# A pair-interaction kernel: sums in batches of three, three and two units, x_lo two products later, K split further ahead

## The chip, the cores and the metric

The kernel runs on one core of one Trainium2 chip. The metric is the device time of one execution in microseconds (us). Before the change three timed runs gave 866.42, 866.48 and 867.35, so the median is 866.48.

## The reference, cut to what matters

Each of 2048 rows looks up one 64-wide vector in each of 32 tables. Each of the 496 pairs of fields gives one number, a bilinear form with its own 64 x 64 matrix; these numbers, with 16 dense features, go through a three-layer network.

```python
e = jnp.stack([tbl_0[ids[:, 0]], ..., tbl_31[ids[:, 31]]], axis=1)      # 2048 x 32 x 64
row, col = np.triu_indices(32, k=1)                                     # 496 pairs
z = jnp.einsum('bni,oni,bno->bn', e[:, row], kernel, e[:, col])         # 2048 x 496
h = jnp.concatenate([z, dense_ctx], axis=1)                             # 2048 x 512
h = jnp.maximum(h @ W_top1 + b_top1, 0.0)
h = jnp.maximum(h @ W_top2 + b_top2, 0.0)
y = h @ W_top3
```

## The kernel before, in words

The batch is cut into 8 chunks of 256 rows (CHUNKS). In a chunk the fields are taken four at a time, which the code calls a four (q = 0 to 7), and the pair work is cut into 64 items, so g, the number of an item over the whole run, goes from 0 to 511. The engines each run a list that is written out by hand in order of g, and wait for one another by semaphores.

For a four, POOL gathers eight pieces (`landing`, 4 slots, L299), PE transposes them (`transpose_four`, L316), and ACT copies the result twice: to `xt` (L416, which must wait until the last chunk's products have read the place) and, rounded, to `x_hi` (L421). VectorE (DVE in the profile) makes the rest, `x_lo = xt - x_hi` (`split_four`, L495), in 3 slots. The matrices K are treated in the same way at the start: 16 loads of 512 KB on SP's queue (`load_k`, L239), `k_hi` on ACT (L408), `k_lo` on DVE (`split_k`, L489). The function `fours_at(g)` says which four stands behind item g, for PE, ACT and DVE alike.

For an item, `contract(g)` on PE makes 12 matmuls (hi x hi, lo x hi and hi x lo) into one of **three** slots of `t_ps` (T_SLOTS). It waits until the product of item g - 3 is done (L324). `multiply(g)` on DVE multiplies the slot with the factors (L518, 128 x 1024) into one of 9 slots of `product`. Two items are a unit; `sum_unit(u)` on PE (L345) adds a unit's products over the partitions into `z_ps`, with 8 matmuls. Sixteen units fill a block, which ACT copies out (L427). `units_at(g)` says which units are summed behind `contract(g)`: before, two units behind each fourth item (g = 2 modulo 4). In this text a **round** is what PE does from the first contraction behind a sum to the first contraction behind the next sum: a burst of contractions, the sum, and the transposes if a four stands there. All rounds before have bursts of four.

In the last chunk DVE also splits five pieces of the network's operands (`split_piece`, L523, behind items 50, 53, 56, 59 and 62 of the chunk), and the network follows on PE (L371 to L400).

Of the kernel before, what the change touches and what calls it, by code (L numbers as in the profile page):

```python
# [42 lines left out]
TOTAL = CHUNKS * N_ITEMS  # L43
# [3 lines left out]
UNITS_PER_BLOCK = UNITS // BLOCKS  # L47
ITEMS_PER_BLOCK = 2 * UNITS_PER_BLOCK
# [44 lines left out]

SUM_EVERY, SUM_AT = 4, 2


FOUR_AT = (-10, -6, -2, 2, 10, 18, 30, 42)
FIRST_FOUR_AT = (-1, -1, 3, 7, 14, 22, 30, 42)  # L100


K_BEFORE_FOUR = (4, 8, 12, 16)


PIECE_ITEMS = (48, 51, 54, 57, 60)
# [2 lines left out]
def fours_at(g):  # L109
    return [(c, q) for c in range(CHUNKS) for q in range(FOURS)  # L110
            if g == c * N_ITEMS + FOUR_AT[q] and c or g == FIRST_FOUR_AT[q] and not c]


def units_at(g):

    if g % SUM_EVERY != SUM_AT:
        return ()
    return [u for u in ((g - 6) // 2, (g - 4) // 2) if u >= 0]


def block_at(g):

    n, rest = divmod(g - SUM_AT, ITEMS_PER_BLOCK)
    return n - 1 if rest == 0 and n > 0 else None


def build(nc, ids, dense_t, tables, kern, w1, b1, w2, b2, w3, out):
# [3 lines left out]
    with ctx:  # L131
# [68 lines left out]
        k_split_done = sem("k_split_done")  # L200
# [24 lines left out]
        def k_part(tensors, n):  # L225
            return tensors[8 * n // K_STEPS][:, 8 * n % K_STEPS:8 * n % K_STEPS + 8, :]
# [9 lines left out]
        @block.sync  # L236
        def _(sp):
            def load_k(n):
                sp.dma_start(k_part(k_raw, n),  # L239
                             kern[n].rearrange("p (s o) -> p s o", o=P)).then_inc(k_loaded[n], 16)  # L240

            def finish_block(c, b):
                w, part = divmod(c, 2)
                n = c * BLOCKS + b
                sp.wait_ge(z_copied, n + 1)
                sp.dma_start(z_dram[w, 2 * b:2 * b + 2, :, part * CHUNK:(part + 1) * CHUNK].rearrange("s p n -> p s n"),
                             z_stage[:]).then_inc(z_stored, 16)
                sp.wait_ge(z_stored, (n + 1) * 16)
                if part:
                    for n, (rows, row) in enumerate(DENSE_ROWS):  # L250
                        if rows // 2 == b:
                            sp.dma_start(z_dram[w, rows, row:row + 1, :], dense_t[n:n + 1, w * WIDE:(w + 1) * WIDE])\
                              .then_inc(dense_stored, 16)

            def load_z(w):
                sp.wait_ge(dense_stored, 16 * DENSE * (w + 1))
                sp.dma_start(z_raw[:, w], z_dram[w].rearrange("b p n -> p b n")).then_inc(z_loaded[w], 16)

            rows = ids.rearrange("(t p) f -> p t f", p=P)
            sp.dma_start(ids_sb[:, :TILES, :], rows[:, :TILES, :]).then_inc(ids_loaded[0], 16)  # L260
            for n in range(K_PARTS):
                load_k(n)
                if n == 3:
                    sp.dma_start(ids_sb[:, TILES:, :], rows[:, TILES:, :]).then_inc(ids_loaded[1], 16)
            sp.dma_start(b1_sb[:], b1.rearrange("(p m) -> p m", p=P)).then_inc(small_loaded, 16)
            sp.dma_start(b2_sb[:], b2.rearrange("(p m) -> p m", p=P)).then_inc(small_loaded, 16)
            sp.dma_start(w3_sb[:], w3.rearrange("(p m) -> p m", p=P)).then_inc(small_loaded, 16)
            for c in range(CHUNKS):
                for b in range(BLOCKS):
                    finish_block(c, b)  # L270
                    if c == CHUNKS - 1 and b == 0:
                        sp.wait_ge(t_done, c * N_ITEMS + mlp_items)
                        sp.dma_start(w1_raw[:], w1.rearrange("(k p) n -> p k n", p=P)).then_inc(w_loaded, 16)
                        sp.dma_start(w2_raw[:], w2.rearrange("(k p) n -> p k n", p=P)).then_inc(w_loaded, 16)
                        for w in range(WIDES - 1):
                            load_z(w)
            load_z(WIDES - 1)
            sp.wait_ge(y_made, WIDES)
            sp.dma_start(out.rearrange("(c n) o -> c (n o)", c=WIDES), y_sb[0:97:32, :]).then_inc(y_stored, 16)
            sp.wait_ge(y_stored, 16)  # L280
# [24 lines left out]
        def _(pe):  # L305
# [46 lines left out]
            for g in range(TOTAL):  # L352
# [2 lines left out]
                    sum_unit(u)  # L355
                for c, q in fours_at(g):
                    transpose_four(c, q)
            for u in range(units_at(TOTAL - SUM_EVERY + SUM_AT)[-1] + 1, TOTAL // 2):
                sum_unit(u)

            pe.wait_ge(small_loaded, 48)
# [43 lines left out]
        def _(act):  # L405
# [35 lines left out]
            for g in range(-1, TOTAL):  # L441
                for c, q in fours_at(g):
                    while c == 0 and q < len(K_BEFORE_FOUR) and done < K_BEFORE_FOUR[q]:
                        round_k(done)
# [35 lines left out]
        @block.vector  # L480
        def _(dve):
            dve.memset(selector[:], 0.0).then_inc(selector_zeroed, 1)
            dve.wait_ge(selector_zeroed, 1)
            dve.memset(selector[0:D, 30:31], 1.0).then_inc(constants, 1)
            dve.memset(selector[D:P, 31:32], 1.0).then_inc(constants, 1)

            def split_k(n):
                dve.wait_ge(k_rounded, n + 1)
                dve.tensor_tensor(k_part(k_lo, n), k_part(k_raw, n), k_part(k_hi, n).bitcast(F32), op=ALU.subtract)\  # L489
                   .then_inc(k_split_done, 1)  # L490

            def split_four(c, q):
                n = c * FOURS + q
                dve.wait_ge(hi_made, n + 1)
                dve.tensor_tensor(x_lo[:, n % X_SLOTS], xt[:, 2 * q:2 * q + 2, :], x_hi[:, n % X_SLOTS].bitcast(F32),  # L495
                                  op=ALU.subtract).then_inc(lo_made, 1)

            def factor(j):

                (kind, m, k), (_, _, k2) = ITEMS[j]  # L500
                if kind == "own":
                    return xt[:, m - 1:m + 3, :].rearrange("p (s a) n -> p a s n", a=2)
                if k == k2:
                    return xt[:, k:k + 1, :].broadcast_to([P, 4, CHUNK])
                return xt[:, k:k + 4, :].rearrange("p (o s a) n -> p o s a n", o=1, a=2)[:, :, :, 0, :]\
                    .broadcast_to([P, 2, 2, CHUNK])

            def multiply(g):
                dve.wait_ge(t_done, g + 1)
                if g >= PRODUCT_SLOTS:  # L510
                    dve.wait_ge(summed, (g - PRODUCT_SLOTS) // 2 + 1)
                x = factor(g % N_ITEMS)
                out, t = product[:, g % PRODUCT_SLOTS], t_ps[:, g % T_SLOTS]
                if len(x.shape) == 4:
                    out = out.rearrange("p (a s) n -> p a s n", a=2)
                else:
                    t = t.rearrange("p a s n -> p (a s) n")
                dve.tensor_tensor(out, t, x, op=ALU.mult).then_inc(products_done, 1)  # L518

            def split_piece(n):  # L520
                dve.wait_ge(mlp_hi_made, n + 1)
                raw, hi, lo = mlp_pieces[n]
                dve.tensor_tensor(lo, raw, hi.bitcast(F32), op=ALU.subtract).then_inc(mlp_lo_made, 1)  # L523

            done = 0
            for g in range(-1, TOTAL):
                if g >= 0:
                    multiply(g)
                for c, q in fours_at(g):
                    while c == 0 and q < len(K_BEFORE_FOUR) and done < K_BEFORE_FOUR[q]:  # L530
                        split_k(done)
                        done += 1
                    split_four(c, q)
                if g - 2 - (CHUNKS - 1) * N_ITEMS in PIECE_ITEMS:
                    split_piece(PIECE_ITEMS.index(g - 2 - (CHUNKS - 1) * N_ITEMS))

            def hidden1(c):
                for m in range(H1 // P):
                    dve.wait_ge(h1_hi_made, c * 4 + m + 1)
                    dve.tensor_tensor(h1_lo[:, c % 2, m, :], h1_raw[:, c % 2, m, :], h1_hi[:, c % 2, m, :].bitcast(F32), op=ALU.subtract)\  # L540
                       .then_inc(h1_lo_made, 1)

            split_piece(len(PIECE_ITEMS))
            for c in range(WIDES):
                hidden1(c)
                if c + 2 < WIDES:
                    split_piece(len(PIECE_ITEMS) + c + 1)

            dve.wait_ge(l3_done, 1)
            for c in range(WIDES):  # L550
                dve.tensor_copy(y_sb[32 * c:32 * c + 1, :], z_ps[32 * c:32 * c + 1, :]).then_inc(y_made, 1)
# [51 lines left out]
```

## Time and profile before

| what | value |
|---|---|
| median of three runs | 866.48 us |
| the profiled execution, its own time | 866.17 us |
| its span on the core | 864.4 us |
| PE busy (matmuls) | 767.7 us, 89% |
| DVE busy | 675.5 us, 78% |
| POOL busy | 500.2 us, 58% |
| ACT busy | 132.8 us, 15% |
| granted TensorE clock, mean of the span | 0.992 |

Two lines of the page show the span in 40 slices of 21.6 us each. A digit is tenths; PEclk is the clock granted to TensorE, with 9 for nearly all of full speed.

```profile
PE   0368998999899999999899989999899999998997
...
PEclk9979999999999999999999999999999999999999
```

The first three slices are the start, in which PE waits for gathers and for x_lo. From the fifth on the pattern of a chunk repeats, and the last four are the network. A PE that counts as busy can still be held up, since matmuls are pipelined and their ends are modelled; the distances between starts say more than the busy share.

### The profile page before, as it was taken

The page shows a single profiled execution, that of the slowest core. Times are in us where ns is not written, and L with a number is a line of the kernel's source. Part 1 is how long each engine was busy: PE and PEld are TensorE (multiplying, and loading weights), DVE is VectorE, ACT ScalarE, POOL GpSimd, SP SyncE. Part 2 cuts the span into 40 slices and gives each one's busy share as a digit, 9 for nine tenths or more (in the row PEclk, how much of TensorE's full clock was granted, in tenths as well). Part 3 has the DMA queues.
Part 4 walks back from the last instruction along what each step waited for, and adds up shares of the span by engine and source line. Part 5 has one row for each costly group of instructions (what it writes and reads, how often), then busy time and mean ns, then how long its engine had stood idle before and what let it go on. Part 6 is the DMA issues. An engine that isn't in the chain of part 4 may idle for free.

```text
span 864.4 us, 19729 instructions
## 1 busy us (share of the span) xinstructions
PE 767.7 (89%) x8752; PEld 522.6 (60%) x8752; DVE 675.5 (78%) x623; ACT 132.8 (15%) x209; POOL 500.2 (58%) x518
## 2 busy tenths in 40 slices
PE   0368998999899999999899989999899999998997
PEld 0246665666566666666666666666566656665885
DVE  2668888888888887888788878887888888897221
ACT  3511011100111011010110020001101111022542
POOL 7877777776677557755777377755775573000000
PEclk9979999999999999999999999999999999999999
DMA  9311111111011101110111011110111010060100
GB/s 319 123 24 28 39 27 39 28 39 27 22 42 27 33 19 41 27 34 20 40 27 39 15 26 40 27 35 20 41 27 33 20 39 15 14 221 14 49 0 1
DMA packets 30861, 36.83 MB, mean 43 GB/s; under 512 B 13364, under 2 KB 17972, under 8 KB 30776
## 3 DMA queue, kind: packets, MB, share of 16 engines
q0 software_dynamic: 16384, 16.81, 9.1%
q1 hardware_dynamic: 14392, 18.76, 6.4%
q8 instruction: 69, 1.13, 0.5%
q14 instruction: 16, 0.13, 0.0%
HBM read 31.33 MB, written 4.33 MB: 41 GB/s over the span
## 4 chain that ended last, share of the span: by engine, by line
PE 71%; DVE 12%; issue 8%; ACT 5%; POOL 2%; DMA 1%; DVEq 0%; ACTq 0%
PE t_ps L334 33%; PE z_ps L345 27%; DVE product L518 10%; PE x_ps L316 4%; ACT x_hi L421 4%; POOL landing L299 2%; PE t_ps L371 2%; PE t_ps L372 2%; PE t_ps L373 2%; DVE k_lo L489 1%; ACT xt L416 1%; PE t_ps L385 1%; PE t_ps L387 1%; PE t_ps L386 1%; DVE x_lo L495 1%
## 5 line engine op out<-in xcount | busy, mean ns | idle before, releaser
L299 POOL DMA_INDIRECT landing<-tbl,ids_sb x512 | 499.5, 976 | 221.5 <-issue 152.1
L518 DVE TENSOR_TENSOR product<-t_ps,xt 128x1024 f32<-128x1024 f32 x512 | 591.8, 1217 | 36.3 <-PE t_ps L334 35.6
L334 PE MATMUL t_ps<-x_hi,k_hi 64*128 64x256 f32 x2048 | 319.5, 308 | 59.6 <-DVE product L518 43.8
L334 PE MATMUL t_ps<-x_hi,k_lo 64*128 64x256 f32 x2048 | 292.4, 281 | 0.0
L334 PE MATMUL t_ps<-x_lo,k_hi 64*128 64x256 f32 x2048 | 292.1, 281 | 0.0
L334 PEld LDWEIGHTS t_ps<-x_hi,k_hi 64*128 64x128 f32 x2048 | 197.4, 189 | 145.5 <-DVE product L518 122.2
L345 PE MATMUL z_ps<-product,selector 128*32 128x512 f32 x2048 | 246.5, 598 | 2.1 <-DVE product L518 2.1
L334 PEld LDWEIGHTS t_ps<-x_hi,k_lo 64*128 64x128 f32 x2048 | 198.3, 189 | 0.0
L334 PEld LDWEIGHTS t_ps<-x_lo,k_hi 64*128 64x128 f32 x2048 | 198.0, 189 | 0.0
L416 ACT ACTIVATE xt<-x_ps 128x512 f32<-128x512 f32 x64 | 38.3, 599 | 617.0 <-PE x_ps L316 617.0
L495 DVE TENSOR_TENSOR x_lo<-xt,x_hi 128x512 fp32r<-128x512 f32 x64 | 44.3, 693 | 90.6 <-ACT x_hi L421 90.6
L345 PEld LDWEIGHTS z_ps<-product,selector 128*32 128x32 f32 x2048 | 53.4, 109 | 96.2 <-DVE product L518 40.1
L316 PEld LDWEIGHTS x_ps<-identity,landing 128*128 128x128 f32 x256 | 27.4, 143 | 80.2 <-issue 69.7
L316 PE MATMUL x_ps<-identity,landing 128*128 128x128 f32 x256 | 42.9, 291 | 29.1 <-DMA landing<-tbl,ids_sb 29.1
L421 ACT ACTIVATE x_hi<-x_ps 128x512 fp32r<-128x512 f32 x64 | 37.9, 592 | 2.2 <-PE t_ps L334 2.2
L540 DVE TENSOR_TENSOR h_lo<-h_raw,h_hi 128x512 fp32r<-128x512 f32 x16 | 11.1, 691 | 29.6 <-ACT h_hi L463 29.6
L371 PE MATMUL t_ps<-z_hi,w_hi 128*128 128x512 f32 x64 | 25.0, 391 | 0.0
L372 PE MATMUL t_ps<-z_lo,w_hi 128*128 128x512 f32 x64 | 24.9, 389 | 0.0
L373 PE MATMUL t_ps<-z_hi,w_lo 128*128 128x512 f32 x64 | 24.9, 389 | 0.0
L489 DVE TENSOR_TENSOR k_lo<-k_raw,k_hi 128x1024 fp32r<-128x1024 f32 x16 | 18.8, 1221 | 7.0 <-ACT k_hi L408 6.9
L427 ACT ACTIVATE z_stage<-z_ps 128x512 f32<-128x512 f32 x16 | 9.7, 603 | 59.4 <-PE z_ps L345 59.4
L523 DVE TENSOR_TENSOR z_lo<-z_raw,z_hi 128x2048 fp32r<-128x2048 f32 (+1 forms) x5 | 9.3, 1865 | 10.6 <-ACT z_hi L438 10.6
(29 smaller groups left out, 155.7 us busy)
## 6 DMA issues: line engine op xcount, KB each, us to landing
k_raw<-kern SPq DMA_DIRECT2D x16, 512.0 KB, 8.9
landing<-tbl,ids_sb POOLq DMA_INDIRECT x512, 2.4
z_scratch<-z_stage SPq DMA_DIRECT2D x16, 256.0 KB
z_raw<-z_scratch SPq DMA_DIRECT2D x4, 1024.0 KB, 10.4
z_scratch<-dense_t SPq DMA_DIRECT2D x64, 2.0 KB
w_raw<-w SPq DMA_DIRECT2D x1, 1024.0 KB, 5.6
w_raw<-w SPq DMA_DIRECT2D x1, 512.0 KB, 6.5
ids_sb<-ids SPq DMA_DIRECT2D x1, 224.0 KB, 8.5
```

The source lines that it names most:

```text
L299: pool.indirect_dma_start(out=landing[:, n % LANDING, t, a, :], out_offset=None, in_=tables[f][:, :], in_offset=bass.IndirectOffsetOnAxis( ...
L316: last = pe.transpose(x_ps[:, a, t * P:(t + 1) * P], landing[:, n % LANDING, t, 2 * a:2 * a + 2].rearrange("p a d -> p (a d)"), identity[:])
L334: last = pe.matmul(t_ps[:, g % T_SLOTS, group, half, :], k[(2 * j + half) // K_STEPS][rows, (2 * j + half) % K_STEPS, :], x[rows, (c * FOU ...
L345: last = pe.matmul(z_ps[32 * i:32 * i + 32, :], selector[:, 30 - 2 * r:62 - 2 * r], product[:, g % PRODUCT_SLOTS, 2 * group:2 * group + 2, ...
L371: pe.matmul(bank, w1_hi[:, k, out_cols], z_hi[:, c % 2, k, :], start=(k == 0), stop=False)
L372: pe.matmul(bank, w1_hi[:, k, out_cols], z_lo[:, c, k, :], start=False, stop=False)
L373: last = pe.matmul(bank, w1_lo[:, k, out_cols], z_hi[:, c % 2, k, :], start=False, stop=(k == Z_ROWS - 1))
L416: act.activation(xt[:, 2 * q:2 * q + 2, :], x_ps[:], ACT.Copy)
L421: act.activation(x_hi[:, n % X_SLOTS], x_ps[:], ACT.Copy).then_inc(hi_made, 1)
L489: dve.tensor_tensor(k_part(k_lo, n), k_part(k_raw, n), k_part(k_hi, n).bitcast(F32), op=ALU.subtract)\
L495: dve.tensor_tensor(x_lo[:, n % X_SLOTS], xt[:, 2 * q:2 * q + 2, :], x_hi[:, n % X_SLOTS].bitcast(F32), op=ALU.subtract).then_inc(lo_made, 1)
L518: dve.tensor_tensor(out, t, x, op=ALU.mult).then_inc(products_done, 1)
```

## The change

The diff, cut to its core:

```diff
-SUM_EVERY, SUM_AT = 4, 2
-FOUR_AT = (-10, -6, -2, 2, 10, 18, 30, 42)
+BATCHES = (range(0, 3), range(3, 6), range(6, 8), range(8, 11), range(11, 14), range(14, 16))
+FOUR_AT = (-14, -8, -2, 2, 8, 18, 30, 40)
 FIRST_FOUR_AT = (-1, -1, 3, 7, 14, 22, 30, 42)
-K_BEFORE_FOUR = (4, 8, 12, 16)
+K_BEFORE_FOUR = (6, 12, 16)
+K_AHEAD = 4
+LO_BEHIND = 2
...
 def units_at(g):
-    if g % SUM_EVERY != SUM_AT:
-        return ()
-    return [u for u in ((g - 6) // 2, (g - 4) // 2) if u >= 0]
+    n, rest = divmod(g - 4, ITEMS_PER_BLOCK)
+    return [n * UNITS_PER_BLOCK + u for batch in BATCHES if n >= 0 and rest == 2 * batch[-1] for u in batch]
...
             def load_k(n):
+                if n >= K_AHEAD:
+                    sp.wait_ge(k_split_done, n - K_AHEAD + 1)
...
                 for c, q in fours_at(g):
-                    while c == 0 and q < len(K_BEFORE_FOUR) and done < K_BEFORE_FOUR[q]:
-                        split_k(done)
-                        done += 1
-                    split_four(c, q)
+                    if c == 0:
+                        while q < len(K_BEFORE_FOUR) and done < K_BEFORE_FOUR[q]:
+                            split_k(done)
+                            done += 1
+                        split_four(c, q)
+                for c, q in fours_at(g - LO_BEHIND):
+                    if c:
+                        split_four(c, q)
```

Four things change. Sums now stand behind items 8, 14, 18, 24, 30 and 34 of each 32 (that is, g - 4 is twice the last unit of the batch), with 3, 3, 2, 3, 3 and 2 units. The fours of a chunk stand behind items -14, -8, -2, 2, 8, 18, 30 and 40 of it, each right behind a sum; those of chunk 0 keep their places. From chunk 1 on x_lo stands two products later on DVE. And the 16 K splits stand ahead of the first three fours (6, 6 and 4) where they stood ahead of the first four (4 each), while a K load from the fifth on waits for a split four places ahead. No instruction of PE, DVE, ACT or POOL is added or dropped.

On PE, in chunk 1 to 7, this is a round before, from the end of one sum to the end of the next; between the first item's rows and the next sum stand 24 rows of contractions, each three of them half an item (t_ps is the contraction's result, x_ps the transposes', z_ps the sum):

```order
L345 MATMUL z_ps<-product,selector 32x512 x8
L316 MATMUL x_ps<-identity,landing 128x128 x4
L334 MATMUL t_ps<-x_hi,k_hi 128x256 x2
L334 MATMUL t_ps<-x_hi,k_lo 128x256 x2
L334 MATMUL t_ps<-x_lo,k_hi 128x256 x2
...
L345 MATMUL z_ps<-product,selector 32x512 x8
```

And this is a round of the changed kernel with a batch of three; here the rows between the sums are 36:

```order
L351 MATMUL z_ps<-product,selector 32x512 x12
L322 MATMUL x_ps<-identity,landing 128x128 x4
L340 MATMUL t_ps<-x_hi,k_hi 128x256 x2
L340 MATMUL t_ps<-x_hi,k_lo 128x256 x2
L340 MATMUL t_ps<-x_lo,k_hi 128x256 x2
...
L351 MATMUL z_ps<-product,selector 32x512 x12
```

A burst has six contractions where it had four, and its sum 12 matmuls where it had 8; every third round stays at four and 8.

On DVE, the start before (k_lo is a K split, product a product, x_lo a four's split):

```order
L489 TENSOR_TENSOR k_lo<-k_raw,k_hi 128x1024 x4
L495 TENSOR_TENSOR x_lo<-xt,x_hi 128x512
L489 TENSOR_TENSOR k_lo<-k_raw,k_hi 128x1024 x4
L495 TENSOR_TENSOR x_lo<-xt,x_hi 128x512
L518 TENSOR_TENSOR product<-t_ps,xt 128x1024 x4
L489 TENSOR_TENSOR k_lo<-k_raw,k_hi 128x1024 x4
L495 TENSOR_TENSOR x_lo<-xt,x_hi 128x512
L518 TENSOR_TENSOR product<-t_ps,xt 128x1024 x4
L489 TENSOR_TENSOR k_lo<-k_raw,k_hi 128x1024 x4
L495 TENSOR_TENSOR x_lo<-xt,x_hi 128x512
```

And now:

```order
L495 TENSOR_TENSOR k_lo<-k_raw,k_hi 128x1024 x6
L501 TENSOR_TENSOR x_lo<-xt,x_hi 128x512
L495 TENSOR_TENSOR k_lo<-k_raw,k_hi 128x1024 x6
L501 TENSOR_TENSOR x_lo<-xt,x_hi 128x512
L524 TENSOR_TENSOR product<-t_ps,xt 128x1024 x4
L495 TENSOR_TENSOR k_lo<-k_raw,k_hi 128x1024 x4
L501 TENSOR_TENSOR x_lo<-xt,x_hi 128x512
L524 TENSOR_TENSOR product<-t_ps,xt 128x1024 x4
L501 TENSOR_TENSOR x_lo<-xt,x_hi 128x512
```

Four splits moved from ahead of the fourth x_lo to ahead of the first two.

## Rows read from the trace of the kernel before

**Rows 1.** The page, busy engines and costliest groups (columns: busy, mean ns, idle before).
```profile
PE 767.7 (89%) x8752; PEld 522.6 (60%) x8752; DVE 675.5 (78%) x623; ACT 132.8 (15%) x209; POOL 500.2 (58%) x518
...
L518 DVE TENSOR_TENSOR product<-t_ps,xt 128x1024 f32<-128x1024 f32 x512 | 591.8, 1217 | 36.3 <-PE t_ps L334 35.6
```

**Rows 2.** The waits: who waited for whom, total us, times, longest.
```profile
PEld t_ps L334 <- DVE product L518: 122.2, 189, 1.3
DVE x_lo L495 <- ACT x_hi L421: 90.6, 62, 8.9
```

**Rows 3.** Timeline of PE, a round without transposes (start, length, what, idle before).
```profile
453.09 0.39 PE L334 MATMUL t_ps<-x_hi,k_hi 64*128 64x256 f32 x2
...
453.90 0.28 PE L334 MATMUL t_ps<-x_hi,k_hi 64*128 64x256 f32 x2
...
455.39 0.39 PE L334 MATMUL t_ps<-x_hi,k_hi 64*128 64x256 f32 x2
...
456.30 1.92 PE L345 MATMUL z_ps<-product,selector 128*32 128x512 f32 x16
458.15 0.39 PE L334 MATMUL t_ps<-x_hi,k_hi 64*128 64x256 f32 x2
```

**Rows 4.** Timeline of DVE, rounds with and without x_lo.
```profile
405.62 0.69 DVE L495 TENSOR_TENSOR x_lo<-xt,x_hi 128x512 fp32r<-128x512 f32 x1 [1.24 <-ACT x_hi L421]
406.22 4.61 DVE L518 TENSOR_TENSOR product<-t_ps,xt 128x1024 f32<-128x1024 f32 x4
...
418.95 0.69 DVE L495 TENSOR_TENSOR x_lo<-xt,x_hi 128x512 fp32r<-128x512 f32 x1 [1.66 <-ACT x_hi L421]
...
454.11 4.62 DVE L518 TENSOR_TENSOR product<-t_ps,xt 128x1024 f32<-128x1024 f32 x4 [0.44 <-PE t_ps L334]
```

**Rows 5.** Timeline of PE and its weight loads, a round behind transposes.
```profile
402.40 0.13 PEld L345 LDWEIGHTS z_ps<-product,selector 128*32 128x32 f32 x4 [0.30 <-DVE product L518]
402.83 0.13 PEld L345 LDWEIGHTS z_ps<-product,selector 128*32 128x32 f32 x4 [0.30 <-issue]
403.80 0.42 PEld L316 LDWEIGHTS x_ps<-identity,landing 128*128 128x128 f32 x4 [0.84 <-issue]
...
404.39 0.19 PEld L334 LDWEIGHTS t_ps<-x_hi,k_hi 64*128 64x128 f32 x2 [0.17 <-DVE product L518]
...
407.50 0.19 PEld L334 LDWEIGHTS t_ps<-x_hi,k_hi 64*128 64x128 f32 x2 [0.90 <-DVE product L518]
...
410.26 0.42 PEld L316 LDWEIGHTS x_ps<-identity,landing 128*128 128x128 f32 x4 [0.84 <-issue]
```

**Rows 6.** Timeline of DVE, the last chunk.
```profile
696.65 0.69 DVE L495 TENSOR_TENSOR x_lo<-xt,x_hi 128x512 fp32r<-128x512 f32 x1 [1.66 <-ACT x_hi L421]
...
770.62 3.48 DVE L518 TENSOR_TENSOR product<-t_ps,xt 128x1024 f32<-128x1024 f32 x3
...
775.15 3.48 DVE L518 TENSOR_TENSOR product<-t_ps,xt 128x1024 f32<-128x1024 f32 x3
```

**Rows 7.** Timeline of PE, the start.
```profile
48.74 1.93 PE L345 MATMUL z_ps<-product,selector 128*32 128x512 f32 x16
...
51.50 0.65 PE L316 MATMUL x_ps<-identity,landing 128*128 128x128 f32 x4
58.12 0.58 PE L334 MATMUL t_ps<-x_hi,k_hi 64*128 64x256 f32 x2 [5.97 <-DVE x_lo L495]
```

**Rows 8.** Timeline of DVE, the start.
```profile
22.66 4.63 DVE L489 TENSOR_TENSOR k_lo<-k_raw,k_hi 128x1024 fp32r<-128x1024 f32 x4 [0.25 <-ACT k_hi L408]
...
52.76 4.62 DVE L489 TENSOR_TENSOR k_lo<-k_raw,k_hi 128x1024 fp32r<-128x1024 f32 x4
```

**Rows 9.** Timeline of POOL, the start: one gather each.
```profile
25.01 1.96 POOL L299 DMA_INDIRECT landing<-tbl,ids_sb  x1 [0.30 <-issue]
27.28 0.94 POOL L299 DMA_INDIRECT landing<-tbl,ids_sb  x1 [0.30 <-issue]
```

**Rows 10.** The page, DMA issues (last column: us from issue to landing).
```profile
k_raw<-kern SPq DMA_DIRECT2D x16, 512.0 KB, 8.9
```

More of the change, by code:

```diff
@@ L114, in units_at @@
 def units_at(g):
-    if g % SUM_EVERY != SUM_AT:
-        return ()
-    return [u for u in ((g - 6) // 2, (g - 4) // 2) if u >= 0]
+    n, rest = divmod(g - 4, ITEMS_PER_BLOCK)
+    return [n * UNITS_PER_BLOCK + u for batch in BATCHES if n >= 0 and rest == 2 * batch[-1] for u in batch]
 def block_at(g):
-    n, rest = divmod(g - SUM_AT, ITEMS_PER_BLOCK)
-    return n - 1 if rest == 0 and n > 0 else None
+    units = units_at(g)
+    return units[-1] // UNITS_PER_BLOCK if units and units[-1] % UNITS_PER_BLOCK == UNITS_PER_BLOCK - 1 else None
 def build(nc, ids, dense_t, tables, kern, w1, b1, w2, b2, w3, out):
@@ L357, in _ @@
                     transpose_four(c, q)
-            for u in range(units_at(TOTAL - SUM_EVERY + SUM_AT)[-1] + 1, TOTAL // 2):
+            for u in range(max(u for g in range(TOTAL) for u in units_at(g)) + 1, TOTAL // 2):
                 sum_unit(u)
```

## The prediction

> **What bounds the kernel now.** I read the page first, then the waits, then the timelines of PE and DVE over single rounds, and last the start. The page shows PE busy for 767.7 of 864.4 us and DVE for 675.5 [rows 1]; PE sets the pace and DVE is second. The waits show what holds PE: its weight loads for contractions wait 122.2 us in 189 places for products, and DVE's x_lo waits 90.6 us for ACT's x_hi [rows 2]. The two are one story, which the timelines tell.
>
> A round without transposes [rows 3]: PE starts a burst at 453.09, the second item at 453.90 (0.81 for an item that restarts), the fourth at 455.39, the sum at 456.30, and the next burst at 458.15. A round is 5.06 us. DVE starts its first product 1.02 us behind the burst's start, at 454.11; a product takes 1.22, and the next starts every 1.13 ((4.62 - 1.22) / 3) [rows 4]. The first one ends at 455.33, and the fourth contraction starts 0.06 later: it waits for its slot, the third item back. So a burst of four just fits what three slots allow.
>
> A round behind transposes [rows 5]: transposes at 403.80, first contraction 0.59 later, next transposes at 410.26, so 6.46 a round. Of that 5.06 is the plain round and 0.59 the transposes; the other 0.81 is a stall. DVE has x_lo first in its order, waits 1.24 for ACT, and does the first product only at 406.22 [rows 4]; it ends at 407.44, and the fourth contraction starts at 407.50 with an idle time of 0.90 ahead of it. That is the rule of three slots again.
>
> A chunk: the x_lo with the wait of 1.66 stands once in each, at 418.95 and at 696.65 [rows 4, 6], three chunks apart, so a chunk takes 92.57. Sixteen plain rounds are 80.9, eight transposes 4.7, and the remaining 6.9 are stalls of x_lo (0.86 for each of the eight).
>
> **Term 1, batches of three.** I lay out a burst of six from its start at 0 with the same numbers. Products end at 2.24, 3.37 and 4.51. The fourth contraction starts at 2.30, as before. The fifth needs the second product: 3.43, where it could have begun at 3.11. The sixth needs the third: 4.57. It ends 0.81 later, and the sum begins 0.10 behind it (before: 455.39 + 0.81 to 456.30), at 5.47. Half a unit of a sum takes 0.43 [rows 5], so a unit takes 0.86; three take 2.58, and 0.14 for the switch back (before: 1.85 for two units) makes 2.72. The round is 8.19 for six items. Of 16 items, two rounds of six and one of four take 2 x 8.19 + 5.06 = 21.44, where four rounds took 20.24: +1.20. One switch in four is saved (some 0.3 with its restart), but each burst of six stalls twice for a slot. A chunk has four such groups: **+4.8 us a chunk.** DVE cannot cover it: its sixth product starts at 1.02 + 5 x 1.13 = 6.67 and ends at 7.9, ahead of the next burst at 8.19; it then stands idle until 9.21.
>
> **Term 2, x_lo two products later.** The old stall goes, ahead of chunks 1 to 7: **-6.9 a chunk.** ACT's x_hi is done while DVE does two products. But x_lo takes 0.61 of DVE (405.62 to 406.22) between the second and the third product, and the third is what the sixth contraction waits for. Behind six of the eight fours of a chunk stands a burst of six (those at -14, -8, 2, 8, 18 and 40), behind two a burst of four, in which the third product holds nobody. So 6 x 0.61 = 3.7 comes back. The four at -14 costs some 0.2 more: xt may only be overwritten when item 51's product is done (`last_factor` of q = 0), which is the first of that burst, and from there ACT needs some 1.1 us, about one product, until x_lo can start. With 0.1 for small overhangs: **+4.0.** Transposes stay at 4.7 a chunk; they were behind sums and are so now.
>
> A chunk goes from 92.57 by +4.8 - 6.9 + 4.0 to about 94.4, and six chunks (1 to 6) give **+11**.
>
> **Term 3, the last chunk.** Its first 48 items have three groups of 16 (+3.6) and five fours: 5 x 0.86 = 4.3 goes and 4 x 0.61 + 0.1 = 2.5 comes, +1.8. In the last 16 items DVE was the bound, with 4.53 us for three products and a piece [rows 6], and it does the same work; I put 0 there. **+1.8.**
>
> **Term 4, chunk 0 from item 8 on.** Seven bursts of six cost 0.60 each, +4.2. The four fours of chunk 0 keep their x_lo at once and so their stall; of the three that stand there for chunk 1, the stalls fall from 2.6 to 1.4. Two fours (behind items 22 and 42) now stand inside a burst, with an extra switch, some +0.3. **+3.3.**
>
> **Term 5, the start.** Before, contraction 8 starts at 58.12, after 5.97 idle, for x_lo [rows 7]; ahead of that x_lo DVE did four K splits in 4.62 from 52.76 [rows 8]. Those go, so up to 4.5 is won. Three things take it back. First, four more splits stand ahead of x_lo of the first two fours, beside POOL's gathers: four splits in 22.66 to 27.29 [rows 8] stretch gathers from 0.94 to 1.96 [rows 9], two in that stretch by 1.0 each, so some 0.5 a split and 2.0 for four. The first rounds are bound by the gathers. Second, the two units that stood in the wait behind item 6, from 48.74 [rows 7], are now summed behind item 8, outside any wait: 1.86. Third, that sum falls where the matmuls still show the lower clock: the first one at 58.12 is 0.58 long [rows 7], against 0.39 in a warm burst [rows 3]; I put 0.6. Together -4.5 + 2.0 + 1.9 + 0.6 = **0**.
>
> The K loads' new wait (SP; behind it stand only later K loads and three small ones that the network needs) I price at nothing. The cover is that K parts are used two microseconds or more after they can be there: load n goes out when split n - 4 is done. The row shows 8.9 us from issue to landing [rows 10], with up to 16 in the queue. If a load took so long now, the last splits ahead of the second x_lo would be late and the start would slip by some 4.3. With -4.5 at the other end (no price on POOL, the sum hidden), term 5 runs from -4.5 to +5.
>
> On POOL's price the Trainium skill says more ("SBUF — State Buffer", the section "SBUF: two separate sides"): VectorE and GpSimd share a pair of ports as an exclusive lock, and descriptors for a gather are not written while VectorE holds it. This trace agrees in kind, and not in full: during four splits in a row two gathers still got through. By a full lock the four splits would cost 4.6 in place of 2.0, and the total would be 2.6 higher, inside the range.
>
> **The sum.** +11 + 1.8 + 3.3 + 0 = +16 (rounded down from 16.1). Against the profiled execution's own time, 866.17 (its span is 864.4; the rest lies around it), that gives 882; the median of the runs is 0.3 higher, which changes nothing. The forecast is 881.9.
>
> **The rivals.**
> *The bursts of six run without a stall* (chance 0.05). If PE were not bound by slots, or DVE caught up, term 1 would be a saving of one switch in four (-1 a chunk) and x_lo would be hidden whole: -7.9 in each of six chunks, -5 in the last (five fours) and -3 in chunk 0 (three), so 811. It decides as soon as fifth contractions start without a wait. Against it: fourth contractions start 0.06 behind the first product's end in both kinds of round [rows 3, 4, 5], T_SLOTS stays 3, and a fifth contraction has nothing but the second product to wait for.
> *The batches cost what I say and x_lo costs nothing* (0.03): +4.8 - 6.9 + 0.3 = -1.8 in each of six chunks, -0.6 in the last, +1.9 in chunk 0: 857. It would need slack on DVE inside a burst of six; there is none by the layout above.
> *The start goes worse* (0.11): K loads at 8.9 us or gathers held for whole splits, 886 to 888.
> *The start goes better* (0.08): -4.5, 877.
> *The clock falls* (0.03): each burst of six holds two waits, 0.3 each, and the granted level could drop to 1.2 GHz for stretches. Against it, the full level held over rounds with 0.90 idle, and restarted contractions are 0.39 long in them too [rows 3, 5]. If a tenth of the pair work (some 750 us) ran at half the clock, that is up to +75, well over 900.
> *The change does not do what it says* (0.02): a DVE or ACT wait in the shared lists that cancels it, 866.
>
> **How the numbers follow.** The forecast's case has 0.68; with the two starts 0.87, all slower. The likeliest case spans 877 to 887 for the rounding of the stalls (0.3 a chunk) and the start. The range is 874 to 889, which leaves the fast rivals and the clock out. Under 0.2% (1.7 us) a measurement of this kernel cannot tell from no change. Faster: 0.05 + 0.03 = 0.08 (part of it small). Same: 0.02. Slower: 0.90.
>
> **What would show it.** In the changed profile: rounds of 8.2 us with a fifth and a sixth contraction that start 0.06 behind products; rounds of 9.4 where transposes and x_lo are in it; x_lo with no wait for ACT, or 0.2 once a chunk; a chunk of 94.4; contraction 8 near 55.5 with a sum of three units behind it. Wrong it would be if fifth contractions started with no idle time, if a unit of a sum cost less than 0.86 in a batch of three, or if the first product came much later than 34.5.

## The result, and the profile after

The changed kernel takes 879.12 us (median of 4 runs, 878.63 to 879.73) against 866.45 for the kernel before (4 runs): a ratio of 1.0149, with a 95% interval of 1.0131 to 1.0166. It is 1.5% slower, some 12.7 us. The forecast was 881.9, in a range of 874 to 889.

The page of the changed kernel, its span, busy time, and the costliest group:

```profile
span 877.7 us, 19729 instructions
...
PE 780.3 (89%) x8752; PEld 528.8 (60%) x8752; DVE 672.8 (77%) x623; ACT 133.2 (15%) x209; POOL 491.5 (56%) x518
...
L524 DVE TENSOR_TENSOR product<-t_ps,xt 128x1024 f32<-128x1024 f32 x512 | 593.1, 1215 | 128.1 <-PE t_ps L340 127.7
```

Two things changed against [rows 1]. DVE's products now wait 128.1 us for PE, where it was 36.3: in long bursts of contractions followed by long sums, DVE runs dry. And PE counts as busy for 780.3 us with the same 8752 matmuls, 12.6 more than before, which shows how little the busy share says here: waits of a few tenths hide in matmuls whose ends are modelled.

The waits of the changed kernel (who for whom, total us, times, longest):

```profile
DVE product L524 <- PE t_ps L340: 127.7, 86, 3.9
...
PEld t_ps L340 <- DVE product L524: 104.4, 176, 2.2
...
PE t_ps L340 <- DVE product L524: 46.0, 112, 0.9
...
DVE x_lo L501 <- ACT x_hi L427: 11.2, 4, 3.6
```

The wait of x_lo for x_hi fell from 90.6 to 11.2 us, so that part of the change does what it says. The waits of contractions for products hardly fell (122.2 to 104.4 in the weight loads). They moved: before, the fourth contraction waited for a product that x_lo had held up; now the fifth and the sixth wait in every burst of six. The timeline of PE over a round of six without transposes in front of it (start, length, what, idle before). The trace lists eight matmuls for a unit's sum where the kernel calls four, so a sum of three units is x24 here, and the x12 that was counted by calls:

```profile
462.92 0.39 PE L340 MATMUL t_ps<-x_hi,k_hi 64*128 64x256 f32 x2
...
465.23 0.39 PE L340 MATMUL t_ps<-x_hi,k_hi 64*128 64x256 f32 x2
...
466.36 0.39 PE L340 MATMUL t_ps<-x_hi,k_hi 64*128 64x256 f32 x2
...
467.49 0.39 PE L340 MATMUL t_ps<-x_hi,k_hi 64*128 64x256 f32 x2 [0.15 <-DVE product L524]
...
468.40 2.78 PE L351 MATMUL z_ps<-product,selector 128*32 128x512 f32 x24
471.11 0.66 PE L322 MATMUL x_ps<-identity,landing 128*128 128x128 f32 x4
```

From the burst's start at 462.92 the fourth contraction starts at 2.31, the fifth at 3.44, the sixth at 4.57, the sum at 5.48, and the transposes at 8.19. That answers to the plain round of four in [rows 3], where the sum started at 3.21 and the round was over at 5.06. With the 5.06 of a round of four, two rounds of six and one of four take 21.4 for 16 items; four of four took 20.2.

A round of six behind transposes:

```profile
439.70 0.39 PE L340 MATMUL t_ps<-x_hi,k_hi 64*128 64x256 f32 x2
...
442.00 0.39 PE L340 MATMUL t_ps<-x_hi,k_hi 64*128 64x256 f32 x2
...
443.13 0.39 PE L340 MATMUL t_ps<-x_hi,k_hi 64*128 64x256 f32 x2 [0.16 <-DVE product L524]
...
444.86 0.39 PE L340 MATMUL t_ps<-x_hi,k_hi 64*128 64x256 f32 x2 [0.75 <-DVE product L524]
...
445.77 2.78 PE L351 MATMUL z_ps<-product,selector 128*32 128x512 f32 x24
```

Here the sixth contraction starts at 5.16 after 0.75 idle, and the sum at 6.07. The timeline of DVE says why (the last row is a chunk later):

```profile
440.72 2.36 DVE L524 TENSOR_TENSOR product<-t_ps,xt 128x1024 f32<-128x1024 f32 x2 [1.89 <-PE t_ps L340]
442.99 0.68 DVE L501 TENSOR_TENSOR x_lo<-xt,x_hi 128x512 fp32r<-128x512 f32 x1
443.59 4.61 DVE L524 TENSOR_TENSOR product<-t_ps,xt 128x1024 f32<-128x1024 f32 x4
449.51 4.62 DVE L524 TENSOR_TENSOR product<-t_ps,xt 128x1024 f32<-128x1024 f32 x4 [1.31 <-PE t_ps L340]
...
537.29 0.68 DVE L501 TENSOR_TENSOR x_lo<-xt,x_hi 128x512 fp32r<-128x512 f32 x1
```

DVE does two products, then x_lo in 0.60, then four products; the third ends 0.6 later than without x_lo, and the sixth contraction waits for it. There is no wait for ACT at x_lo any more [rows 4]. The x_lo at 442.99 comes back at 537.29: a chunk is 94.30 (94.29 by the mean of six), where it was 92.57 [rows 4, 6].

The start, on PE:

```profile
30.94 1.12 PE L322 MATMUL x_ps<-identity,landing 128*128 128x128 f32 x4 [12.62 <-DMA landing<-tbl,ids_sb]
34.05 0.58 PE L340 MATMUL t_ps<-x_hi,k_hi 64*128 64x256 f32 x2 [1.99 <-DVE x_lo L501]
...
50.97 0.66 PE L322 MATMUL x_ps<-identity,landing 128*128 128x128 f32 x4
53.62 0.58 PE L340 MATMUL t_ps<-x_hi,k_hi 64*128 64x256 f32 x2 [1.99 <-DVE x_lo L501]
...
55.20 3.68 PE L351 MATMUL z_ps<-product,selector 128*32 128x512 f32 x24
58.81 0.39 PE L340 MATMUL t_ps<-x_hi,k_hi 64*128 64x256 f32 x2
```

Contraction 8 starts at 53.62, 4.5 us earlier than in [rows 7], and the sum of three units behind it takes 3.61 to the next contraction, against 2.71 in the round at 462.92. The granted clock is 0.74 over the one and 1.00 over the other.

The whole difference, by the starts of products in the two traces: product 0 comes 1.2 later (35.74 for 34.54); from product 0 to 15 it takes 3.3 less; from 15 to 64, 3.1 more; the six chunks 10.4 more; the last chunk 2.0 more. Product 15 is a fair place to cut, because behind item 14 both kernels have summed six units. The sum is +13.3 before rounding, which is the difference of the spans (877.7 and 864.4).

### The profile page after: what moved, and what is told of

It reads as the page before. It is cut to its first block, busy times and chain, and to the rows that moved or that the text cites. A ratio compares the mean times of both kernels' runs of the same rounds, so it can differ in the third digit from the quotient of the medians.

```text
span 877.7 us, 19729 instructions
## 1 busy us (share of the span) xinstructions
PE 780.3 (89%) x8752; PEld 528.8 (60%) x8752; DVE 672.8 (77%) x623; ACT 133.2 (15%) x209; POOL 491.5 (56%) x518
## 3 DMA queue, kind: packets, MB, share of 16 engines
q8 instruction: 69, 1.13, 0.5%
## 4 chain that ended last, share of the span: by engine, by line
PE 68%; DVE 15%; issue 12%; POOL 2%; ACT 2%; DMA 1%; DVEq 0%; ACTq 0%
PE t_ps L340 31%; PE z_ps L351 26%; DVE product L524 13%; PE x_ps L322 4%; POOL landing L305 2%; PE t_ps L377 2%; PE t_ps L379 2%; PE t_ps L378 2%; PE t_ps L393 1%; PE t_ps L392 1%; PE t_ps L391 1%; ACT xt L422 1%; ACT x_hi L427 1%; DVE x_lo L501 1%; DMA landing<-tbl,ids_sb 1%
## 5 line engine op out<-in xcount | busy, mean ns | idle before, releaser
L524 DVE TENSOR_TENSOR product<-t_ps,xt 128x1024 f32<-128x1024 f32 x512 | 593.1, 1215 | 128.1 <-PE t_ps L340 127.7
L305 POOL DMA_INDIRECT landing<-tbl,ids_sb x512 | 490.8, 959 | 236.3 <-issue 150.9
L340 PE MATMUL t_ps<-x_hi,k_hi 64*128 64x256 f32 x2048 | 324.8, 313 | 60.5 <-DVE product L524 46.0
L340 PEld LDWEIGHTS t_ps<-x_hi,k_hi 64*128 64x128 f32 x2048 | 196.5, 188 | 137.1 <-DVE product L524 104.4
L351 PE MATMUL z_ps<-product,selector 128*32 128x512 f32 x2048 | 242.3, 602 | 1.2 <-DVE product L524 1.2
L351 PEld LDWEIGHTS z_ps<-product,selector 128*32 128x32 f32 x2048 | 57.0, 110 | 112.4 <-issue 52.5
L501 DVE TENSOR_TENSOR x_lo<-xt,x_hi 128x512 fp32r<-128x512 f32 x64 | 43.9, 686 | 11.9 <-ACT x_hi L427 11.2
L414 ACT ACTIVATE k_hi<-k_raw 128x1024 fp32r<-128x1024 f32 x16 | 16.2, 1056 | 9.5 <-DMA k_raw<-kern 9.5
```

Of the source, the lines that this page charges most:

```text
L305: pool.indirect_dma_start(out=landing[:, n % LANDING, t, a, :], out_offset=None, in_=tables[f][:, :], in_offset=bass.IndirectOffsetOnAxis( ...
L340: last = pe.matmul(t_ps[:, g % T_SLOTS, group, half, :], k[(2 * j + half) // K_STEPS][rows, (2 * j + half) % K_STEPS, :], x[rows, (c * FOU ...
L351: last = pe.matmul(z_ps[32 * i:32 * i + 32, :], selector[:, 30 - 2 * r:62 - 2 * r], product[:, g % PRODUCT_SLOTS, 2 * group:2 * group + 2, ...
```

## Experiments

**Theory A**: a contraction waits for the product three items back, because `t_ps` has three slots; nothing else in a round stalls PE. It gives a round's length from the durations of single instructions. The rivals were that x_lo costs its time wherever it stands (B), and that the batches are neutral (C). All times are medians; ratios are against the kernel before on the same chip. The diffs start from the changed kernel: with `LO_BEHIND = 0` x_lo stands at once behind its four's item, with `K_AHEAD = 16` no K load waits, and with the sums in pairs, FOUR_AT = (-10, -6, -2, 2, 10, 18, 30, 42), K_BEFORE_FOUR = (4, 8, 12, 16) and both of these it is the kernel before. A chunk's length is the distance of the first products of two chunks in the trace.

**x_lo alone.** Sums in pairs, the fours' places and K as before:

```diff
-BATCHES = (range(0, 3), range(3, 6), range(6, 8), range(8, 11), range(11, 14), range(14, 16))
+BATCHES = tuple(range(u, u + 2) for u in range(0, 16, 2))
-FOUR_AT = (-14, -8, -2, 2, 8, 18, 30, 40)
+FOUR_AT = (-10, -6, -2, 2, 10, 18, 30, 42)
-K_BEFORE_FOUR = (6, 12, 16)
-K_AHEAD = 4
+K_BEFORE_FOUR = (4, 8, 12, 16)
+K_AHEAD = 16
```

> The kernel before with only x_lo moved two products later from chunk 1 on; sums in pairs, places of the fours, K order and K loads as before. Theory A (a stall comes only from a product that a contraction needs for its slot): in bursts of four the third and fourth product hold nobody, so all stalls of x_lo go: a chunk 92.57 - 6.9 = 85.7 to 86.0, the last chunk about 86.5, in all 817 to 822. Rival B (x_lo two products later costs its 0.61 us wherever it stands, since PE and DVE are both nearly full): 8 x 0.61 comes back, a chunk about 90.5, in all 850 or so.

Measured: 821.29, ratio 0.948 (0.9458 to 0.9502). A chunk takes 86.03. B falls: with bursts of four all of the 6.9 us a chunk goes but 0.4. This part of the change, inside a whole that is slower, is worth 44 us alone.

**Batches alone**, with x_lo at once, K as before:

```diff
-FOUR_AT = (-14, -8, -2, 2, 8, 18, 30, 40)
+FOUR_AT = (-10, -8, -2, 2, 8, 18, 30, 40)
-K_BEFORE_FOUR = (6, 12, 16)
-K_AHEAD = 4
-LO_BEHIND = 2
+K_BEFORE_FOUR = (4, 8, 12, 16)
+K_AHEAD = 16
+LO_BEHIND = 0
```

> The kernel before with only the sums in batches of 3, 3 and 2 and the fours behind them as far as x_lo at once allows (the four of q = 0 stays at item -10, which is then inside a burst). x_lo at once, K as before. Theory A: batches cost +4.8 a chunk and the old stalls of x_lo (6.9) stay, a chunk 96 to 98, in all 888 to 898. Rival C (the batches are neutral or a gain, and what was lost in the changed kernel comes from x_lo's new place): a chunk of 91.5 to 92.6, in all 860 to 867.

Measured: 892.6, ratio 1.0315 (1.0294 to 1.0335), a chunk of 95.88 (a touch below the 96 to 98 expected). C falls: batches of three cost 3.3 us a chunk even where the old stall stays. By the prediction's numbers it would have been 4.8. The 1.5 between them is the four at -10, which stands inside a burst of six, behind its fourth contraction: that burst starts at 507.54, and its sum at 513.01, 5.47 later, as in a burst without transposes or x_lo. So the 0.59 of the transposes and the stall of 0.86 are hidden once a chunk.

**Everything of the change but the batches**, with the fours' places as before:

```diff
-BATCHES = (range(0, 3), range(3, 6), range(6, 8), range(8, 11), range(11, 14), range(14, 16))
-FOUR_AT = (-14, -8, -2, 2, 8, 18, 30, 40)
+BATCHES = tuple(range(u, u + 2) for u in range(0, 16, 2))
+FOUR_AT = (-10, -6, -2, 2, 10, 18, 30, 42)
```

> The changed kernel with sums in pairs, and the places of the fours as before: x_lo two products later and the K part stay. Theory A: the two gains add, 821.3 for x_lo alone less 3.3 for the K part, 817.5 to 819, which puts the price of the batches (with the fours' places) at some 61 us. Rival C (the batches are not what lost the time): near 879 or at least above 850.

Measured: 818.7, ratio 0.9455 (0.9439 to 0.9471), a chunk of 86.02. The batches with the fours' places cost 60 us of the changed kernel's time, where the batches alone cost the kernel before 27 (892.6 against 865.6). The two parts do not add: moving x_lo gains 6.5 us a chunk with pairs and 1.6 with batches of three (95.88 to 94.29, though one four stands elsewhere there), because in a burst of six x_lo stands ahead of a product that a contraction needs.

**x_lo three products later** in the changed kernel, `LO_BEHIND = 3`:

> The changed kernel with x_lo three products later in place of two. Theory A: the third product is the last that a contraction of a burst of six waits for (the sixth), so x_lo behind it holds nobody: 6 x 0.61 = 3.7 less a chunk, a chunk 90.4 to 91.7, in all 853 to 860. Rival B (its 0.61 costs wherever it stands): no change, 878 to 880.

Measured: 862.04, ratio 0.9948 (0.9931 to 0.9964), a chunk of 91.87. B falls again, and A's size was a little too large: 2.4 a chunk came back, not 3.7, just outside what was expected (91.7 and 860 us). The trace shows the rest, two contractions a chunk on PE:

```profile
427.47 0.38 PE L340 MATMUL t_ps<-x_hi,k_hi 64*128 64x256 f32 x2 [0.85 <-DVE x_lo L501]
...
450.77 0.38 PE L340 MATMUL t_ps<-x_hi,k_hi 64*128 64x256 f32 x2 [0.85 <-DVE x_lo L501]
```

These two wait for x_lo itself. The four of q = 3 stands at item 2 (66 in the run), its x_lo now behind product 5, and its first item, 8, is the sixth of that burst; the four of q = 5 at 18 has its first item at 24, the sixth again. In four other rounds the stall is gone: the sum starts at 5.47.

**Length of bursts**, all with x_lo two products later and K as before: one unit a sum (bursts of two), and four units (bursts of eight).

```diff
+BATCHES = tuple(range(u, u + 1) for u in range(16))
+FOUR_AT = (-10, -6, -2, 2, 10, 18, 30, 42)
...
+BATCHES = (range(0, 4), range(4, 8), range(8, 12), range(12, 16))
+FOUR_AT = (-14, -6, -2, 2, 10, 18, 26, 42)
```

> Sums of one unit behind every second item, so bursts of two; x_lo two products later, K and the fours' places as before the change. Theory A (slots and switches): no contraction waits for a slot; a round is 0.81 + 0.72 + 0.10 + 0.86 + 0.14 = 2.63 us for two items, a chunk 32 x 2.63 + 4.7 = 88.9, in all 838 to 844: slower than pairs, by the switches alone. Rival (shorter bursts are always better, since DVE never runs dry): below 821.

> Sums of four units, so bursts of eight; x_lo two products later, K as before, the fours behind items -14, -6, -2, 2, 10, 18, 26 and 42 of a chunk. Theory A: the eighth contraction waits for the fifth product, 1.02 + 1.22 + 4 x 1.13 + 0.06 = 6.82, the sum starts at 7.73 and takes 3.58: a round of 11.3 us for eight items, a chunk 90.5 + 4.7 + some 4 of x_lo, 98 to 100, in all 905 to 925. Rival (what a batch of three costs is one fixed loss a batch): bursts of eight are then no worse than bursts of six, 870 to 885.

Measured: 841.12 (ratio 0.9714, a chunk of 88.67) and 917.42 (ratio 1.0585, a chunk of 98.93). Between them stand pairs with 821.29 and bursts of six, in the run without the K part below, with 881.96 and 94.33. Of the four lengths tried, four contractions are best: shorter pays for switches, longer for slots. It is no fixed loss a batch, as a round of eight shows on PE:

```profile
500.06 0.38 PE L340 MATMUL t_ps<-x_hi,k_hi 64*128 64x256 f32 x2
...
502.35 0.39 PE L340 MATMUL t_ps<-x_hi,k_hi 64*128 64x256 f32 x2
...
503.48 0.39 PE L340 MATMUL t_ps<-x_hi,k_hi 64*128 64x256 f32 x2 [0.16 <-DVE product L524]
...
504.62 0.39 PE L340 MATMUL t_ps<-x_hi,k_hi 64*128 64x256 f32 x2 [0.15 <-DVE product L524]
...
505.75 0.39 PE L340 MATMUL t_ps<-x_hi,k_hi 64*128 64x256 f32 x2 [0.15 <-DVE product L524]
...
506.88 0.39 PE L340 MATMUL t_ps<-x_hi,k_hi 64*128 64x256 f32 x2 [0.15 <-DVE product L524]
...
507.79 3.64 PE L351 MATMUL z_ps<-product,selector 128*32 128x512 f32 x32
511.36 0.66 PE L322 MATMUL x_ps<-identity,landing 128*128 128x128 f32 x4
```

The fourth contraction just fits; from the fifth on each starts 1.13 or 1.14 behind the one before, DVE's distance of two products, where an unhindered one would follow in 0.72 to 0.81. The sum starts at 7.73, as laid out beforehand. In bursts of eight DVE also waits for the sums, because `product` has nine slots (64.1 us in 62 places; there is no such wait in the changed kernel). PE does not feel it: its round of 11.30 is the one laid out from the slots of `t_ps` alone (11.3).

**Two slots in place of three**, with pairs and x_lo two products later:

```diff
-                if g >= T_SLOTS:
-                    pe.wait_ge(products_done, g - T_SLOTS + 1)
+                if g >= 2:
+                    pe.wait_ge(products_done, g - 2 + 1)
...
-                out, t = product[:, g % PRODUCT_SLOTS], t_ps[:, g % T_SLOTS]
+                out, t = product[:, g % PRODUCT_SLOTS], t_ps[:, g % 2]
```

> Sums in pairs and x_lo two products later, but only two of the three slots of t_ps are used; K and the fours' places as before the change. Theory A (a contraction waits for the product so many items back as there are slots): the third contraction starts at 2.30, the fourth at 3.43, the sum at 4.34, a round is 6.19, a chunk 16 x 6.19 + 4.7 = 103.7, in all 945 to 960. Rival (slots are not the bound, the matmuls are): under 840.

Measured: 959.89, ratio 1.1084 (1.1065 to 1.1102), a chunk of 103.79. PE over a round:

```profile
504.08 0.39 PE L340 MATMUL t_ps<-x_hi,k_hi 64*128 64x256 f32 x2
...
506.38 0.39 PE L340 MATMUL t_ps<-x_hi,k_hi 64*128 64x256 f32 x2 [0.61 <-DVE product L524]
...
507.51 0.39 PE L340 MATMUL t_ps<-x_hi,k_hi 64*128 64x256 f32 x2 [0.15 <-DVE product L524]
...
508.42 1.92 PE L351 MATMUL z_ps<-product,selector 128*32 128x512 f32 x16
510.27 0.39 PE L340 MATMUL t_ps<-x_hi,k_hi 64*128 64x256 f32 x2
```

The third contraction starts at 2.30, the fourth at 3.43, the sum at 4.34, the round ends at 6.19. With the slot count changed and nothing else, the wait moved one contraction forward, to the hundredth of a microsecond. That is the most direct evidence for A: it is the count of slots, and no property of the sums.

**The K part alone**, on the kernel before, and the same without the wait of SP. Both have the sums, the fours' places and x_lo as in the kernel before; the diff is of the second against the first:

```diff
 K_BEFORE_FOUR = (6, 12, 16)
-K_AHEAD = 4
+K_AHEAD = 16
```

> The kernel before with only the K part: splits 6, 6 and 4 ahead of the first three fours, loads from the fifth on waiting for the split four places ahead. Theory A: chunks 1 to 7 unchanged at 92.57; the start wins the 4.5 us of four splits ahead of contraction 8 and loses 1.2 for a later first product; the sum behind item 6 stays in a shade. In all -3 to -4, 862.5 to 863.5. Rival D (the new wait of SP and the late gathers cost what the splits give): 865.5 to 867.

> As k_only (the kernel before with the splits 6, 6 and 4), but without SP's new wait: all K loads go out at once. Theory E (the first product came 1.2 us late because the loads that wait, still run at 26 to 32 us beside the second four's gathers): the first product is back at 33.8 to 34.8 and the whole is 1 us or so faster than k_only, 861 to 862. Rival F (it came late because two more splits a four stand ahead of x_lo and beside POOL): the first product stays at 35.5 or later and the time at 862.3 or above.

Measured: 862.31 (ratio 0.9957, 0.9943 to 0.9971) and 861.73 (ratio 0.9958, 0.9943 to 0.9973). The K splits further ahead are worth 3 to 4 us, so rival D falls. Of the wait of SP the traces say more than the times, and the first product decides for E and against F. The first product starts at 35.72 with it and at 33.80 without; over all kernels of this study it starts at 35.7 to 36.3 with the wait (5 of them) and at 33.8 to 34.8 without (9), whether the splits stand 6 or 4 ahead. In these windows (start, length, then busy us of PE, weight loads, DVE, ACT, POOL; granted clock; the DMA engines' share; GB/s), first with the wait:

```profile
20.00:26.00 6.00, 0.00 (x0) 0.00 (x0) 4.90 (x5) 4.24 (x5) 5.08 (x4) 1.00 0.57 174
26.00:32.00 6.00, 1.07 (x4) 0.71 (x4) 2.45 (x2) 1.20 (x2) 4.79 (x4) 1.00 1.02 339
```

and without:

```profile
20.00:26.00 6.00, 0.00 (x0) 0.00 (x0) 5.19 (x5) 6.00 (x8) 4.90 (x4) 1.00 1.03 389
26.00:32.00 6.00, 1.12 (x4) 0.72 (x4) 3.10 (x4) 2.04 (x4) 4.80 (x4) 1.00 0.34 102
```

With the wait the last K loads run at 26 to 32 us, at a DMA share of 1.02, where the second four's gathers land; without it they are through by then. The transposes of that four start at 30.93 and 29.00. But the two medians differ by less than their runs scatter (861.75 to 865.21 and 860.15 to 864.05), so a cost of the wait is shown for the first product only, and not for the whole time. The spans of the two traces (863.4 and 858.4) give no price either: they are the slowest and the fastest run of their kernels, and in the first a stretch from 787.6 to 791.0, inside the network, has a granted clock of 0.50. From the last product on that trace takes 77.2, the other 75.6.

**The changed kernel without the K part:**

```diff
-K_BEFORE_FOUR = (6, 12, 16)
-K_AHEAD = 4
+K_BEFORE_FOUR = (4, 8, 12, 16)
+K_AHEAD = 16
```

> The changed kernel without the K part (splits 4, 4, 4 and 4 and no wait of SP). It prices the K part in the changed kernel. Theory A with the start as the trace of the changed kernel shows it (contraction 8 4.5 us earlier, the sum of the first batch 3.6 us outside any wait): 3 to 4.5 us slower than the changed kernel, 882 to 884. Rival (the prediction's term 5, which said that the K part and the moved first sum cancel): the K part alone wins 2.5 and no more, 881 to 882.

Measured: 881.96, ratio 1.0187 (1.0167 to 1.0207), at the border of both expectations: the K part wins about 3 us there (2.8 by the medians, 3.3 by the ratios).

**Chunk 0 as well.** Two tries on top of the kernel with pairs, to move x_lo of chunk 0's later fours. First, one product later for the fifth and sixth four and two for the seventh and eighth:

```diff
-                    if c == 0:
+                    if c == 0 and q < 4:
...
+                for c, q in fours_at(g - 1):
+                    if c == 0 and q in (4, 5):
+                        split_four(c, q)
                 for c, q in fours_at(g - LO_BEHIND):
-                    if c:
+                    if c or q > 5:
```

> Sums in pairs, fours' places as before, K part of the change, x_lo two products later, and in chunk 0 too: one product later for its fifth and sixth four, two for its seventh and eighth. Theory A: each of these four x_lo gives back its stall of 0.8, so 2.5 to 3.3 us below the 818.7 of the same without it: 815 to 816.5. Rival (chunk 0 is bound by gathers there): no change, 818 to 819.

Measured: 819.81, ratio 0.9465, no gain over 818.7, and the mechanism behind A's number was wrong for two of the four. PE:

```profile
68.60 0.39 PE L340 MATMUL t_ps<-x_hi,k_hi 64*128 64x256 f32 x2 [2.01 <-DVE x_lo L501]
...
81.43 0.58 PE L340 MATMUL t_ps<-x_hi,k_hi 64*128 64x256 f32 x2 [2.01 <-DVE x_lo L501]
```

In the kernel with x_lo at once the same two contractions wait 1.08 and 1.09. These fours stand at items 14 and 22, and their first items are 16 and 24, the second of the burst. PE waits for x_lo itself, and one product ahead of it makes that wait longer. Second, with those two left at once and without SP's wait:

```diff
-K_AHEAD = 4
+K_AHEAD = 16
...
-                    if c == 0:
+                    if c == 0 and q < 6:
...
-                    if c:
+                    if c or q > 5:
```

> Sums in pairs, fours' places as before, splits 6, 6 and 4 without SP's wait, x_lo two products later in chunks 1 to 7 and for the seventh and eighth four of chunk 0, whose first items are six later; the fifth and sixth keep theirs at once, because their items come two later. Theory A: two stalls of 0.8 go against the 818.7 with x_lo at once in chunk 0, and the first product comes 1 to 2 us earlier without the wait: 815.5 to 817.5. Rival: what is left of chunk 0 is bound elsewhere, 818 to 819.

Measured: 814.64 (5 runs, 813.75 to 815.45), ratio 0.9406 (0.939 to 0.9421), 0.9 us better than expected and the fastest version, 5.9% below the kernel before. Its page:

```profile
span 812.0 us, 19729 instructions
...
PE 762.6 (94%) x8752; PEld 520.8 (64%) x8752; DVE 672.0 (83%) x623; ACT 133.1 (16%) x209; POOL 499.8 (62%) x518
```

and DVE over a round with x_lo:

```profile
503.66 2.35 DVE L524 TENSOR_TENSOR product<-t_ps,xt 128x1024 f32<-128x1024 f32 x2 [1.03 <-PE t_ps L340]
505.93 0.68 DVE L501 TENSOR_TENSOR x_lo<-xt,x_hi 128x512 fp32r<-128x512 f32 x1
506.53 6.87 DVE L524 TENSOR_TENSOR product<-t_ps,xt 128x1024 f32<-128x1024 f32 x6
```

DVE goes through six products behind x_lo without a wait, and PE is at 94%.

## Why the prediction was right, and where it missed

**Term 1, the batches: right in kind and size.** Fifth and sixth contractions start at 3.44 and 4.57 for 3.43 and 4.57 forecast, the sum at 5.48 for 5.47, the round ends at 8.19 as laid out. The burst lengths and the two slots confirm the rule in both directions. The rival in which bursts of six run without a stall is out.

**Term 2, x_lo: right within 0.4.** It said -6.9 and +4.0 a chunk; with pairs 6.5 of the 6.9 went. All 8 waits of DVE for ACT are gone in a chunk, six rounds a chunk have the sixth contraction 0.60 late, and once a chunk, behind the four at -14, the sum starts at 6.25 and not at 6.07, the 0.2 of the wait for item 51's product. A chunk took 94.29 for 94.4, and six chunks +10.4 for +11.

**Term 3, the last chunk:** +2.0 for +1.8.

**Term 4, chunk 0 from item 8 on: +3.3 forecast, and in part luck.** From product 15 to 64 it was +3.1, and the burst of six before that (items 9 to 14) has 0.6 by the same layout, so +3.7. But one sum fell into a stretch at the lower clock, which no term held. PE, and the window over that stretch (the granted clock is the last figure but two):

```profile
81.24 4.31 PE L351 MATMUL z_ps<-product,selector 128*32 128x512 f32 x24
...
81.24:84.40 3.16, 3.16 (x18) 0.79 (x20) 1.22 (x1) 0.00 (x0) 2.55 (x3) 0.50 0.16 31
```

In the kernel with the batches alone the same sum takes 2.78 at a granted clock of 1.00, and the kernel before has no stretch at the lower clock between 62.0 and the end of its network. Without the 1.5 the term is +2.2. The bursts of six need not be the cause: the trace of the first of the two tries on chunk 0, with pairs, has such a stretch from 81.4 to 84.8. That is a small part of the rival in which the clock falls; from 84.4 on the pair work ran at the full level.

**Term 5, the start: this step failed in its parts.** It said 0, from -4.5 + 2.0 + 1.9 + 0.6, with contraction 8 near 55.5; it starts at 53.62. From the start to product 15 the traces show -2.1, and without the 0.6 that belongs to term 4, -2.7. The step that was wrong is "two units that stood in the wait behind item 6": they did not stand in a wait. In [rows 7] the transposes at 51.50 have no idle time in front of them; PE came to them straight from the sum and one contraction. The gathers had landed, so the sum was on the path before as well, and moving it cost nothing but its slower run. Without the K part, but with the sum moved, the transposes start at 49.40, 2.1 earlier, of which an earlier first product is 0.7. The lower clock was sized at 0.6 and was 0.9 (3.61 against 2.71).

POOL's price of 2.0 was too large, and it was not paid on the path. POOL is through with the second four's gathers at 25.8 to 26.5 in the seven kernels with 12 splits beside the first two fours, and at 24.4 to 25.5 in six with 8; the kernel before, also with 8, is the odd one at 26.97. So four more splits cost POOL about 1 us. But in the two of the seven that have no wait of SP the first product starts at 33.80 and 34.01, no later than with 8 splits. It did come late in the changed kernel, by 1.2, and a first product much later than 34.5 was one of the prediction's signs of being wrong. It came late through the new wait of SP, which the prediction priced at nothing: the K loads, spread out, met the gathers' landing.

By the Trainium skill ("SBUF — State Buffer", the section "SBUF: two separate sides") the shared port pair is an exclusive lock, which a VectorE instruction with two SBUF inputs, as a split is, takes only against a GpSimd operation that reads SBUF. By a full lock four more splits would have cost 4.6; the traces show about 1, so they do not bear out a full lock here.

By the traces the whole was +13.3 for the +16.1 of the terms. Term 5 is 2.7 of the 2.8 between them. Terms 1 and 2 together (10.4 for 11), term 3 and term 4 missed by 0.2 to 0.6 each and cancel, and that they cancel rests on the slow stretch in term 4.

## What to carry to other kernels

Where a producer fills slots faster than a consumer empties them, lay out one burst with the durations of single instructions: the longest burst that does not stall follows from the slot count, and one unit more costs more than the switch that it saves. An instruction that must wait belongs behind the consumer work whose results are needed first and ahead of the producer's own need for it; both limits have to be counted, as both misses here (the sixth contraction, and items 16 and 24) show. And take a change of several parts apart: taken in this order, x_lo was worth -44 us, the K part -3, and the batches +60. The order matters, since the batches taken first cost 27.

## What the runs showed of the hardware that was not expected

A gather is not only late when POOL issues it late. With the K part alone the second four's last gather was issued by 26.09 and its transposes started at 30.93, 4.8 us later; without SP's wait it was 25.82 and 29.00, 3.2 us. These two kernels differ in nothing but the time of the K loads, which ran beside the landing at a DMA share of 1.02 in the one and 0.34 in the other. Throttling a bulk load to keep its queue short moved its traffic to the moment at which the small transfers mattered.
